# A new order for the steps of the attention loop: first-pass score units one to two groups ahead

## The chip, the cores and the metric

One core of a Trainium2 chip. A time is the device time of one execution in microseconds. The kernel before took 2101.91 us (median of 3 runs, 2101.47 to 2102.86). Engines are named as the profile names them: PE is TensorE's matmul, PEld its weight load, DVE VectorE, ACT ScalarE, POOL GpSimd, SP SyncE. L12 is line 12 of the kernel before.

## The reference, cut to what matters

```
x = L0_attn_x                                  # (16, 512, 256)
xn = layernorm(x)
q, k, v = xn @ Wq.T, xn @ Wk.T, xn @ Wv.T      # 16 heads of 16
q, k = rope(q), rope(k)
scores = where(causal, -inf, q k^T / 4)        # per sequence and head, 512 x 512
attn = softmax(scores) v  @ Wo.T
logits = xn @ router_w.T + router_bias         # 32 experts
topk of softmax(logits), 4, renormalised
ffn = sum_topk score * down(silu(gate) * up)  +  down_s(silu(xn @ sgate.T) * (xn @ sup.T))
out = x + attn + ffn
```

## The kernel before, in words

**Phase A** takes the 16 sequences one after the other: attention, the shared expert, the routing, and the scattering of each token's row to the experts' regions in DRAM. Phases B, C and D (the routed experts' blocks and the sum) come after it. The change is in phase A alone.

**One pass of phase A** does the attention of sequence b and, mixed with it, the front half of sequence b+1. Its 127 steps stand by hand in the list ORDER (L82 to L99). Every engine has a handler for the steps that concern it, and `run` (L335 to L348) has each engine walk through the same list: so the order of the list is the order of work on every engine, and in each engine's queue nothing overtakes. The list is used for sequence 0, then 14 times in a loop (Fori, L346), and for sequence 15 without the steps of a next sequence (`attention_steps(False)`, L103, made longer by `last_steps`).

The steps that matter here:
- `gate`, `up`: the shared expert's projections, 4 each (PE L954; ACT tanh L572; DVE `gth` L702 and `up` L710).
- `s1 g u`: the first pass of the scores for head group g (4 groups, 6 units each). PE makes the scores and the mask (L970, L974) in one of two PSUM units; DVE takes the row maxima out of it (L723).
- `negsplit g` (DVE L734, L735), `negT g` (PE L984, ACT L591, then two small DMAs of SP, L418): the negated maxima become rows of q_st.
- `s2 g u`: the second pass, 5 units per group. PE (L1001, L1012) writes one of the same two PSUM units, ACT takes the exponentials out (L600).
- `av g t` (PE L1029), `avT g` (DVE L744 to L757): the weighted values.
- `lnA`, `lnB`, `lnC` (DVE), `xT` (PE L919, ACT L528): layer norm and transposition of the next sequence; its x comes by a DMA of SP (L404).
- `qk j` (4 steps): PE L935; rope products on DVE, L690, L691 and L693; sum and split on POOL, L494 and L498.
- `part0 j`: ACT L548, the step of ACT between POOL's L494 and L498 of the same j.
- `vr t`: values and router (PE L944, ACT L539 and L540).
- `stack 0`, `stack 1`: 12 DMAs each of SP (L398), which put q and k of the next sequence into q_st and k_st; `s1 0 0` and `s1 2 0` wait for them (L965).
- `copy t` (ACT L580) and `scat t` (POOL L508): a token's row, 4 times, scattered by indirect DMA. `copy 2` and `copy 3` wait for the landing of `scat 0` and `scat 1` (L579).
- `down`, `oproj` (PE L1041, L1050; DVE L765), `route`, `rankA` to `rankC`, `ent2`: output and routing.

**What holds a step back.** The two PSUM units are handed out in turn over all `s1`, `s2` and the one `down 0` step of the list, and three PSUM banks over the projections (`plans`, L142 to L158). A PE step waits for the engine that emptied its unit or bank two (three) uses earlier (L897 to L912). The rope products have two buffers (rp1, rp2, by j % 2). In DVE's `qk j` and POOL's `qk j` the waits are these:

```
dve.wait_ge(pe["qk"], NCH * nb + j + 1)                  # DVE, before L690
dve.wait_ge(summed, NCH * nb + j - 1)                    # POOL's L494 of j - 2
...
pool.wait_ge(S["rope"], done("rope", nb, j))             # POOL, before L494
pool.wait_ge(part0_ready, NCH * nb + j + 1)              # between L494 and L498
...
act.wait_ge(summed, NCH * nb + j + 1)                    # ACT, before L548
```

Of the kernel before, what the change touches and what calls it, by code (L numbers as in the profile page):

```python
# [72 lines left out]
def hold(eng, passed):  # L73
# [6 lines left out]


ORDER = [  # L82
    ("rankC",), ("gate", 0), ("placeV",), ("copy", 0), ("scat", 0), ("s1", 0, 0), ("gth", 0), ("up", 0), ("s1", 0, 1),
    ("copy", 1), ("scat", 1), ("s1", 0, 2), ("gate", 1), ("s1", 0, 3), ("s1", 0, 4), ("gth", 1), ("up", 1), ("lnA",),
    ("gate", 2), ("s1", 0, 5), ("negsplit", 0), ("gth", 2), ("s1", 1, 0), ("up", 2), ("s1", 1, 1), ("copy", 2),
    ("ent2",), ("negT", 0), ("scat", 2), ("copy", 3), ("scat", 3), ("gate", 3), ("lnB",), ("lnC",), ("gth", 3), ("up", 3), ("s2", 0, 0), ("s2", 0, 1), ("s2", 0, 2), ("s1", 1, 2), ("xT", 0),
# [10 lines left out]
    ("exps",), ("stack", 1), ("down", 0), ("down", 1), ("rankA",), ("av", 3, 0), ("av", 3, 1), ("av", 3, 2),  # L97
    ("av", 3, 3), ("avT", 3), ("rankB",), ("down", 2), ("down", 3), ("oproj", 0), ("oproj", 1),
]  # L99


def attention_steps(with_next):
    return [s for s in ORDER if with_next or s[0] not in NEXT_STEPS]  # L103


def last_steps(order):


    s, piece = [], 0
    for step in order:  # L110
        s.append(step)
        if step == ("rankC",):
            s.append(("fill_rows",))
        if step[0] == "negT":
            s.append(("fill", step[1]))
        if step[0] == "s2" and step[1:] != (0, 0) and piece < GU_PIECES:
            s.append(("load_gu", piece))
            piece += 1
        if step == ("s2", NG - 1, NU2 - 1):
            s += [("load_d", k) for k in range(D_PIECES)]  # L120
    assert piece == GU_PIECES
    return s
# [12 lines left out]
NEXT_STEPS = ("lnA", "lnB", "lnC", "xT", "tables", "qk", "vr", "part0", "stack", "route", "exps", "rank", "rankA",  # L135
              "rankB")
# [29 lines left out]
def block_kernel(nc, x, wqkvr, wo, wgu_s, wd_s, bias, wgu_e, wd_e, rope_cos, rope_sin, out):  # L166
    values = nc.dram_tensor("values", ((BLANK + 1) * P, ROW), F32, kind="Internal").ap()
    sum_dram = nc.dram_tensor("sum_dram", (TOKENS, D), F32, kind="Internal").ap()
    y_dram = nc.dram_tensor("y_dram", (TOKENS * TOPK, D), F32, kind="Internal").ap()

    ctx = ExitStack()
    with ctx:
        def sb(name, shape, dt=F32, where=None):
            return (where or ctx).enter_context(nc.sbuf_tensor(name, shape, dt))

        def sem(name):
            return ctx.enter_context(nc.semaphore(name))


        ident = sb("ident", [P, P])  # L180
        identb = sb("identb", [P, P], BF16)
        iota_e = sb("iota_e", [P, E])
        counts = sb("counts", [P, E])

        we_gu = sb("we_gu", [P, E * KC * 2 * HE])
        we_d = sb("we_d", [P, E * D])
        ps_g = [ctx.enter_context(nc.psum_tensor(f"ps_g{i}", [P, 512], F32)) for i in range(3)]
        ps_u = [ctx.enter_context(nc.psum_tensor(f"ps_u{i}", [P, 2, 512], F32)) for i in range(2)]
        ps_av = ctx.enter_context(nc.psum_tensor("ps_av", [P, 512], F32))

        phase_a(nc, sb, sem, ident, identb, iota_e, counts, we_gu, we_d, ps_g, ps_u, ps_av, x, wqkvr, wgu_e, wd_e, wo, wgu_s, wd_s, bias,
                rope_cos, rope_sin, values, sum_dram)
        phase_bcd(nc, sb, sem, ident, iota_e, counts, we_gu, we_d, ps_g, ps_u, ps_av, values, sum_dram, y_dram, out)


def phase_a(nc, sb_, sem, ident, identb, iota_e, counts, we_gu, we_d, ps_g, ps_u, ps_av, x, wqkvr, wgu_e, wd_e, wo, wgu_s, wd_s, bias,
            rope_cos, rope_sin, values, sum_dram):
    stack = ExitStack()
    with stack:
        def sb(name, shape, dt=F32):  # L200
            return sb_(name, shape, dt, stack)
# [70 lines left out]
        av = sb("av", [P, SEQ])  # L272
# [5 lines left out]
        gth = sb("gth", [P, SEQ])  # L278
# [36 lines left out]
        neg_parts, tanh_done, av_out, exps, chosen_ready = \  # L315
# [11 lines left out]
            return b * TIMES[name] + k + 1  # L327

        block = stack.enter_context(nc.Block())
        body = attention_steps(True)  # L330
        tail = last_steps(attention_steps(False))

# [1164 lines left out]
```

## Time and profile before

| | |
|---|---|
| median of the runs | 2101.91 us |
| the profiled execution, its own time | 2106.95 us |
| its span, first to last instruction | 2104.9 us |
| TensorE clock granted, mean over the span | 0.935 |
| PE busy | 1787.3 us, 85% of the span |
| DVE busy | 1383.0 us, 66% |
| ACT busy | 802.7 us, 38% |
| POOL busy | 706.4 us, 34% |

Read it so: the time of an execution is a little more than its span, as it takes in what lies before the first and after the last instruction. Phase A ends with its last L765, which starts at 1452.1 us of the span. The granted clock is 1.00 at 2.4 GHz and 0.50 at 1.2 GHz.

### The profile page before, as it was taken

Reading aid. Unit: us, or ns where it says so; the run is one execution under the profiler, and the core shown is the slowest. Engines: PE = TensorE matmul, PEld = TensorE weight load, DVE = VectorE, ACT = ScalarE, POOL = GpSimd, SP = SyncE. Lnnn points to the kernel's source line nnn. Section 1 sums busy time; section 2 is a strip of 40 time slices with the busy share of each in tenths; the row PEclk is TensorE's granted clock in tenths of the full one; section 3 lists DMA queues with packets and bytes.
Section 4 is the critical chain, followed back from the end, with each engine's and each line's share of the span. In section 5 each row is a group of like instructions: output and inputs, shape, how many; then the busy total and the mean of one; then the engine's idle time right before and its main releaser. Section 6 shows DMA issues by size and latency. Waiting matters only on the chain. (4 is left out here: it accounts for less than half of the span.)

```text
span 2104.9 us, 40408 instructions
## 1 busy us (share of the span) xinstructions
PE 1787.3 (85%) x10417; PEld 1084.0 (52%) x10418; DVE 1383.0 (66%) x3462; ACT 802.7 (38%) x1667; POOL 706.4 (34%) x704
## 2 busy tenths in 40 slices
PE   5898999989999899999998999876999999999300
PEld 2354554545545445454454554533788888888200
DVE  5667667676686766866767668543566666666487
ACT  2334343343343434434344334321444444444200
POOL 5313314133141331422323214110455555555200
PEclk8999999999999999999999999966999999999755
DMA  6261642616426155162460633566555555555399
GB/s 135 60 112 33 119 59 73 110 32 119 53 79 113 38 111 75 57 123 38 101 103 29 131 44 87 96 170 187 167 166 165 164 178 171 166 172 172 123 352 325
DMA packets 171114, 253.03 MB, mean 120 GB/s; under 512 B 24757, under 2 KB 120894, under 8 KB 171072
## 3 DMA queue, kind: packets, MB, share of 16 engines
q1 hardware_dynamic: 123136, 164.14, 37.2%
q0 software_dynamic: 26112, 67.42, 9.0%
q10 hardware_dynamic: 21824, 20.98, 3.3%
q8 instruction: 18, 0.29, 0.1%
q14 instruction: 24, 0.20, 0.0%
HBM read 112.54 MB, written 92.70 MB: 98 GB/s over the span
## 5 line engine op out<-in xcount | busy, mean ns | idle before, releaser
L508 POOL DMA_INDIRECT values<-we_gu,slot x256 | 248.6, 971 | 728.6 <-ACT we_gu L580 521.0
L723 DVE TENSOR_REDUCE neg<-ps_u 128x2 f32<-128x768 f32 (+3 forms) x384 | 391.4, 1043 | 154.5 <-PE ps_u L974 150.8
L1237 POOL DMA_INDIRECT y_dram<-yb_all,xg x288 | 283.3, 984 | 225.6 <-issue 165.3
L954 PE MATMUL ps_g<-we_gu 128*128 128x512 f32 x512 | 246.0, 614 | 0.4
L970 PE MATMUL ps_u<-k_st,q_st 48*128 48x128 f32 (+3 forms) x1024 | 186.1, 401 | 56.9 <-DVE neg L723 33.4
L600 ACT ACTIVATE probs<-ps_u 128x1024 f32<-128x1024 f32 x160 | 158.9, 1021 | 152.1 <-PE ps_u L1012 151.8
L600 ACT ACTIVATE we_d<-ps_u 128x1024 f32<-128x1024 f32 x160 | 160.4, 1022 | 133.5 <-PE ps_u L1012 123.6
L1001 PE MATMUL ps_u<-q_st,k_st 50*128 50x512 f32 (+3 forms) x1024 | 165.6, 381 | 51.6 <-DMA q_st<-neg_t 15.6
L970 PEld LDWEIGHTS ps_u<-k_st,q_st 48*128 48x128 f32 x1024 | 88.3, 189 | 193.3 <-issue 78.9
L1289 PE MATMUL ps_u<-we_d,h_t 128*128 x576 | 173.6, 383 | 0.0
L572 ACT ACTIVATE we_gu<-ps_g 128x512 f32<-128x512 f32 x64 | 38.2, 597 | 328.6 <-PE ps_g L954 328.6
L1380 DVE TENSOR_SCALAR wh<-xg 128x1 f32<-128x1 f32 x288 | 44.3, 154 | 173.8 <-ACT tnh L1184 151.7
L1275 PE MATMUL ps_g<-we_gu,x_t 128*128 x576 | 150.1, 383 | 3.9 <-issue 3.9
L1001 PEld LDWEIGHTS ps_u<-q_st,k_st 50*128 50x128 f32 x1024 | 85.3, 192 | 131.1 <-ACT probs L600 37.9
L1275 PE MATMUL ps_av<-we_gu,x_t 128*128 x576 | 149.9, 383 | 1.6 <-issue 1.6
L494 POOL TENSOR_TENSOR we_d<-we_d 128x512 f32<-128x512 f32 x64 | 81.4, 1271 | 177.8 <-DVE we_d L693 174.9
L954 PEld LDWEIGHTS ps_g<-we_gu 128*128 128x128 f32 x512 | 93.5, 195 | 84.3 <-issue 77.0
L1373 DVE COPY x_t<-ps_g 128x256 f32<-128x256 f32 x288 | 120.3, 418 | 11.6 <-PE ps_g L1264 9.5
L974 PE MATMUL ps_u<-mask_qk,identb 128*128 128x128 bf16 (+1 forms) x768 | 125.8, 246 | 0.0
L1041 PE MATMUL ps_u<-w_d,hid 128*128 128x256 f32 x512 | 123.9, 397 | 1.0
L1198 ACT ACTIVATE yb_all<-ps_u 128x256 f32<-128x256 f32 x288 | 110.6, 384 | 30.9 <-PE ps_u L1289 4.6
L935 PE MATMUL ps_g<-we_gu 128*128 128x512 f32 x256 | 121.7, 598 | 0.0
(171 smaller groups left out, 2888.9 us busy)
## 6 DMA issues: line engine op xcount, KB each, us to landing
xg<-values SPq DMA_DIRECT2D x288, 129.0 KB
ys<-y_dram SPq DMA_DIRECT2D x64, 512.0 KB, 5.5
q_st<-we_gu SPq DMA_DIRECT2D x192, 128.0 KB, 6.5
k_st<-we_gu SPq DMA_DIRECT2D x192, 128.0 KB, 8.8
we_gu<-x SPq DMA_DIRECT2D x16, 512.0 KB, 9.9
xres<-x SPq DMA_DIRECT2D x16, 512.0 KB, 8.5
sum_dram<-osum SPq DMA_DIRECT2D x16, 512.0 KB, 8.1
we_gu<-wgu_e ACTq DMA_DIRECT2D x16, 512.0 KB, 5.4
```

What stands on the lines that cost most here:

```text
L508: pool.indirect_dma_start(values[:, :], bass.IndirectOffsetOnAxis(ap=slot[:, k:k + 1], axis=0), xs[:, t % 2, j, :], None).then_inc(scatter ...
L600: nc.scalar.activation(probs[g % 2][:, u, :], ps_u[env[1][step][0]][:, :, :].rearrange("p a n -> p (a n)"), ACT.Exp, scale=SCALE).then_inc ...
L723: nc.vector.tensor_reduce(neg[:, g % 2, i, :, k0:k0 + nk], ps[:, :, 0:nk * n].rearrange("p a (k n) -> p a k n", n=n), AX.X, ALU.max, negat ...
L935: ins = nc.tensor.matmul(ps[:, :], w_qkvr[:, c, lo:lo + P], xn_t[:, c, :], start=(c == 0), stop=(c == KC - 1))
L954: ins = nc.tensor.matmul(ps[:, :], w_gu[:, c, lo:lo + P], xn_t[:, c, :], start=(c == 0), stop=(c == KC - 1))
L970: nc.tensor.matmul(ps[:, a, k * n:(k + 1) * n], q_st[rows, h, i * P:(i + 1) * P], k_st[rows, h, 0:n], start=(k == 0), stop=False, skip_gro ...
L974: ins = nc.tensor.matmul(dst, identb[:], mask_qk[:].rearrange("p (o n) -> p o n", o=1).broadcast_to([P, nk, P]), start=False, stop=True, s ...
L1001: nc.tensor.matmul(ps[:, a, lo:lo + n], k_st[rows, h, kt * P:(kt + 1) * P], q_st[rows, h, kt * P:SEQ], start=(lo == 0), stop=False, skip_g ...
L1041: nc.tensor.matmul(ps[:, t // 2, (t % 2) * D:(t % 2 + 1) * D], hid[:, m, t * P:(t + 1) * P], w_d[:, m, :], start=(t % 2 == 0 and m == 0), ...
L1237: pool.indirect_dma_start(y_dram[:, :], bass.IndirectOffsetOnAxis(ap=ent[k][:, 0:1], axis=0), yb[k][:, :], None, bounds_check=TOKENS * TOP ...
L1275: ins = nc.tensor.matmul(ps_gu[s][:, 0:2 * HE], x_t[s][:, c * P:(c + 1) * P], w_gu[:, bass.ds(e, 1), c, :], start=(c == 0), stop=(c == KC ...
L1289: nc.tensor.matmul(ps_y[s][:, 0:D], h_t[s][:], w_d[:, bass.ds(e, 1), :], start=True, stop=True).then_inc(y_ps, 1)
```

## The change

ORDER is written anew. It holds the same 127 steps. The old order, without the steps of a next sequence, stays as LAST_ORDER for sequence 15; `attention_steps` goes. Nothing in a handler changes. In the new list `s1 0 0` stands ahead of `gate 0`, `s1` of a group stands up to two groups ahead of `s2`, `down 0` comes ahead of `s2 3 4`, and `part0 0` to `part0 3` come later: `part0 0` after `s1 3 5`, `part0 1` after `s2 3 1`, the other two between the last `av` steps.

```
 ORDER = [
-    ("rankC",), ("gate", 0), ("placeV",), ("copy", 0), ("scat", 0), ("s1", 0, 0), ("gth", 0), ("up", 0), ("s1", 0, 1),
-    ("copy", 1), ("scat", 1), ("s1", 0, 2), ("gate", 1), ("s1", 0, 3), ("s1", 0, 4), ("gth", 1), ("up", 1), ("lnA",),
-    ("gate", 2), ("s1", 0, 5), ("negsplit", 0), ("gth", 2), ("s1", 1, 0), ("up", 2), ("s1", 1, 1), ("copy", 2),
-    ("ent2",), ("negT", 0), ("scat", 2), ("copy", 3), ("scat", 3), ("gate", 3), ("lnB",), ("lnC",), ("gth", 3), ("up", 3), ("s2", 0, 0), ("s2", 0, 1), ("s2", 0, 2), ("s1", 1, 2), ("xT", 0),
-    ("xT", 1), ("xT", 2), ("s1", 1, 3), ("xT", 3), ("s1", 1, 4), ("s2", 0, 3), ("vr", 0), ("qk", 0), ("vr", 1),
-    ("s1", 1, 5), ("negsplit", 1), ("part0", 0), ("s2", 0, 4), ("qk", 1), ("negT", 1), ("s1", 2, 0),
-    ("s1", 2, 1), ("av", 0, 0), ("av", 0, 1), ("part0", 1), ("s1", 2, 2), ("s2", 1, 0), ("av", 0, 2), ("av", 0, 3),
-    ("s1", 2, 3), ("s1", 2, 4), ("s1", 2, 5), ("avT", 0), ("qk", 2), ("s2", 1, 1),
-    ("s2", 1, 2), ("negsplit", 2), ("s2", 1, 3), ("part0", 2), ("qk", 3), ("s2", 1, 4), ("negT", 2),
-    ("s1", 3, 0), ("s1", 3, 1), ("part0", 3), ("av", 1, 0), ("av", 1, 1), ("av", 1, 2),
-    ("av", 1, 3), ("s1", 3, 2), ("s2", 2, 0), ("s1", 3, 3), ("vr", 2), ("s1", 3, 4), ("s2", 2, 1),
-    ("avT", 1), ("s2", 2, 2), ("s2", 2, 3), ("vr", 3), ("s1", 3, 5), ("negsplit", 3), ("route",),
-    ("s2", 2, 4), ("negT", 3), ("av", 2, 0), ("av", 2, 1), ("av", 2, 2), ("av", 2, 3), ("s2", 3, 0),
-    ("s2", 3, 1), ("avT", 2), ("stack", 0), ("s2", 3, 2), ("s2", 3, 3), ("rank",), ("s2", 3, 4),
-    ("exps",), ("stack", 1), ("down", 0), ("down", 1), ("rankA",), ("av", 3, 0), ("av", 3, 1), ("av", 3, 2),
-    ("av", 3, 3), ("avT", 3), ("rankB",), ("down", 2), ("down", 3), ("oproj", 0), ("oproj", 1),
+    ("placeV",), ("s1", 0, 0), ("rankC",), ("gate", 0), ("s1", 0, 1), ("s1", 0, 2), ("gth", 0), ("gate", 1),
+    ("s1", 0, 3), ("s1", 0, 4), ("copy", 0), ("scat", 0), ("up", 0), ("s1", 0, 5), ("s1", 1, 0), ("gth", 1),
+    ("negsplit", 0), ("up", 1), ("s1", 1, 1), ("s1", 1, 2), ("copy", 1), ("negT", 0), ("lnA",), ("gate", 2),
+    ("gth", 2), ("s1", 1, 3), ("scat", 1), ("copy", 2), ("gate", 3), ("s1", 1, 4), ("up", 2), ("copy", 3), ("gth", 3),
+    ("s2", 0, 0), ("s2", 0, 1), ("lnB",), ("lnC",), ("up", 3), ("s2", 0, 2), ("s2", 0, 3), ("xT", 0), ("xT", 1),
+    ("s1", 1, 5), ("ent2",), ("s2", 0, 4), ("xT", 2), ("xT", 3), ("negsplit", 1), ("s1", 2, 0), ("s1", 2, 1),
+    ("av", 0, 0), ("s1", 2, 2), ("negT", 1), ("s1", 2, 3), ("av", 0, 1), ("av", 0, 2), ("s1", 2, 4), ("s1", 2, 5),
+    ("scat", 2), ("scat", 3), ("qk", 0), ("s2", 1, 0), ("negsplit", 2), ("qk", 1), ("s2", 1, 1), ("av", 0, 3),
+    ("avT", 0), ("s2", 1, 2), ("qk", 2), ("s2", 1, 3), ("s1", 3, 0), ("qk", 3), ("s2", 1, 4), ("s1", 3, 1),
+    ("negT", 2), ("s1", 3, 2), ("av", 1, 0), ("s1", 3, 3), ("av", 1, 1), ("s1", 3, 4), ("s1", 3, 5), ("part0", 0),
+    ("vr", 0), ("negsplit", 3), ("s2", 2, 0), ("vr", 1), ("s2", 2, 1), ("av", 1, 2), ("negT", 3), ("s2", 2, 2),
+    ("av", 1, 3), ("s2", 2, 3), ("avT", 1), ("vr", 2), ("s2", 2, 4), ("vr", 3), ("s2", 3, 0), ("s2", 3, 1),
+    ("part0", 1), ("av", 2, 0), ("s2", 3, 2), ("route",), ("av", 2, 1), ("stack", 0), ("s2", 3, 3), ("av", 2, 2),
+    ("av", 2, 3), ("down", 0), ("s2", 3, 4), ("down", 1), ("avT", 2), ("exps",), ("rank",), ("av", 3, 0),
+    ("av", 3, 1), ("part0", 2), ("av", 3, 2), ("part0", 3), ("av", 3, 3), ("down", 2), ("down", 3), ("rankA",),
+    ("avT", 3), ("stack", 1), ("rankB",), ("oproj", 0), ("oproj", 1),
+
+LAST_ORDER = [
...
 ]
-
-
-def attention_steps(with_next):
-    return [s for s in ORDER if with_next or s[0] not in NEXT_STEPS]
...
-        body = attention_steps(True)
-        tail = last_steps(attention_steps(False))
+        body, tail = ORDER, last_steps(LAST_ORDER)
```

## Rows read from the trace of the kernel before

**Rows 1.** Two stretches: length, busy per engine (instructions), granted clock, DMA share, GB/s

```profile
138.42:1352.58 1214.16, 1118.59 (x6833) 589.91 (x6832) 852.65 (x1820) 489.83 (x700) 359.92 (x336) 0.98 0.42 80
661.83:747.16 85.33, 78.71 (x489) 41.42 (x488) 60.90 (x130) 34.91 (x50) 25.73 (x24) 1.00 0.43 81
```

**Rows 2.** PE in order of time: start, length, engine, line, operands

```profile
652.33 2.36 PE L1029 MATMUL ps_av<-probs,v_pad 128*32 128x512 f32 x32
654.62 3.72 PE L1041 MATMUL ps_u<-w_d,hid 128*128 128x256 f32 x16
658.18 3.62 PE L1050 MATMUL ps_u<-w_o,attn_t 128*128 128x256 f32 x16
661.63 1.88 PE L954 MATMUL ps_g<-we_gu 128*128 128x512 f32 x4
663.44 0.44 PE L970 MATMUL ps_u<-k_st,q_st 48*128 48x128 f32 x4
...
664.04 1.88 PE L954 MATMUL ps_g<-we_gu 128*128 128x512 f32 x4
665.85 0.50 PE L970 MATMUL ps_u<-k_st,q_st 48*128 48x256 f32 x4
...
666.61 0.45 PE L970 MATMUL ps_u<-k_st,q_st 48*128 48x384 f32 x2
...
682.06 0.50 PE L1001 MATMUL ps_u<-q_st,k_st 50*128 50x512 f32 x2
...
682.70 0.50 PE L1001 MATMUL ps_u<-q_st,k_st 50*128 50x512 f32 x2
...
722.00 1.14 PE L944 MATMUL ps_g<-we_gu 128*128 128x288 f32 x4
723.06 0.50 PE L970 MATMUL ps_u<-k_st,q_st 48*128 48x512 f32 x2
725.61 0.40 PE L984 MATMUL ps_g<-ident_r,neg_p 128*8 128x128 f32 x4 [1.07 <-DVE neg_p L735]
```

**Rows 3.** ACT, POOL and DVE at the rope steps, same columns

```profile
726.05 0.59 ACT L591 ACTIVATE neg_t<-ps_g 8x512 fp32r<-8x512 f32 x1 [0.45 <-PE ps_g L984]
...
695.60 0.63 ACT L548 ACTIVATE we_gu<-we_d 128x512 fp32r<-128x512 f32 x1 [2.41 <-POOL we_d L494]
...
696.38 1.27 POOL L498 TENSOR_TENSOR we_gu<-we_d,we_gu 128x512 fp32r<-128x512 f32 x1 [0.89 <-ACT we_gu L548]
...
712.82 1.28 POOL L494 TENSOR_TENSOR we_d<-we_d 128x512 f32<-128x512 f32 x1 [0.19 <-POOL we_gu L498]
...
691.84 0.69 DVE L690 TENSOR_TENSOR we_d<-ps_g,we_gu 128x512 f32<-128x512 f32 x1 [2.56 <-PE ps_g L935]
...
694.00 1.23 DVE L723 TENSOR_REDUCE neg<-ps_u 128x2 f32<-128x1024 f32 x1
```

**Rows 4.** The DMAs of one stack 0 (L398), 642.7 to 650.5: issue ns, starts, landing

```profile
L398 SPq DMA_DIRECT2D q_st<-we_gu x6: 593/598/604, 642.8 to 646.0; - x6
L398 SPq DMA_DIRECT2D k_st<-we_gu x6: 594/596/608, 646.6 to 649.8; - x6
...
DMA to landing us min/median/max: 3.3/5.4/7.5
```

**Rows 5.** PE after a long wait, and at the lower clock, in order of time

```profile
65.41 0.79 PE L970 MATMUL ps_u<-k_st,q_st 48*128 48x256 f32 x4 [7.11 <-DVE neg L723]
...
1395.44 0.69 PE L970 MATMUL ps_u<-k_st,q_st 48*128 48x128 f32 x4
...
1396.60 0.80 PE L970 MATMUL ps_u<-k_st,q_st 48*128 48x256 f32 x4
...
1397.87 1.08 PE L1029 MATMUL ps_av<-we_d,v_pad 128*32 128x512 f32 x4
```

**Rows 6.** Two stretches that each begin where a long wait of PE ended

```profile
65.41:71.60 6.19, 6.19 (x16) 3.25 (x17) 5.71 (x21) 2.13 (x3) 1.29 (x2) 0.50 0.02 7
1388.59:1399.40 10.81, 10.32 (x48) 4.53 (x52) 5.67 (x7) 2.63 (x3) 0.00 (x0) 0.50 0.61 189
```

More of the change, by code:

```diff
@@ L82 @@
 ORDER = [
+    ("placeV",), ("s1", 0, 0), ("rankC",), ("gate", 0), ("s1", 0, 1), ("s1", 0, 2), ("gth", 0), ("gate", 1),
+    ("s1", 0, 3), ("s1", 0, 4), ("copy", 0), ("scat", 0), ("up", 0), ("s1", 0, 5), ("s1", 1, 0), ("gth", 1),
+    ("negsplit", 0), ("up", 1), ("s1", 1, 1), ("s1", 1, 2), ("copy", 1), ("negT", 0), ("lnA",), ("gate", 2),
+    ("gth", 2), ("s1", 1, 3), ("scat", 1), ("copy", 2), ("gate", 3), ("s1", 1, 4), ("up", 2), ("copy", 3), ("gth", 3),
[9 rows of a table added]
+    ("av", 2, 3), ("down", 0), ("s2", 3, 4), ("down", 1), ("avT", 2), ("exps",), ("rank",), ("av", 3, 0),
+    ("av", 3, 1), ("part0", 2), ("av", 3, 2), ("part0", 3), ("av", 3, 3), ("down", 2), ("down", 3), ("rankA",),
+    ("avT", 3), ("stack", 1), ("rankB",), ("oproj", 0), ("oproj", 1),
+]
+LAST_ORDER = [
     ("rankC",), ("gate", 0), ("placeV",), ("copy", 0), ("scat", 0), ("s1", 0, 0), ("gth", 0), ("up", 0), ("s1", 0, 1),
-    ("copy", 1), ("scat", 1), ("s1", 0, 2), ("gate", 1), ("s1", 0, 3), ("s1", 0, 4), ("gth", 1), ("up", 1), ("lnA",),
+    ("copy", 1), ("scat", 1), ("s1", 0, 2), ("gate", 1), ("s1", 0, 3), ("s1", 0, 4), ("gth", 1), ("up", 1),
     ("gate", 2), ("s1", 0, 5), ("negsplit", 0), ("gth", 2), ("s1", 1, 0), ("up", 2), ("s1", 1, 1), ("copy", 2),
-    ("ent2",), ("negT", 0), ("scat", 2), ("copy", 3), ("scat", 3), ("gate", 3), ("lnB",), ("lnC",), ("gth", 3), ("up", 3), ("s2", 0, 0), ("s2", 0, 1), ("s2", 0, 2), ("s1", 1, 2), ("xT", 0),
[10 rows of a table removed]
-    ("exps",), ("stack", 1), ("down", 0), ("down", 1), ("rankA",), ("av", 3, 0), ("av", 3, 1), ("av", 3, 2),
-    ("av", 3, 3), ("avT", 3), ("rankB",), ("down", 2), ("down", 3), ("oproj", 0), ("oproj", 1),
-]
-def attention_steps(with_next):
-    return [s for s in ORDER if with_next or s[0] not in NEXT_STEPS]
+    ("ent2",), ("negT", 0), ("scat", 2), ("copy", 3), ("scat", 3), ("gate", 3), ("gth", 3), ("up", 3), ("s2", 0, 0),
[8 rows of a table added]
+    ("down", 3), ("oproj", 0), ("oproj", 1),
+]
 def last_steps(order):
```

8 rows, old and new, of the table LAST_ORDER are left out of this document.

## The prediction

> **What bounds the kernel now.** I read the stretches first, then the timelines. The loop's 14 passes run from one L765 (the last addition of a pass) at 138.42 us to another at 1352.58: 1214.16 us, 86.73 a pass, PE busy 92% of it [rows 1]. A pass at full clock takes 85.33, with PE busy for 78.71 and DVE for 60.90. So PE sets the pace, and what it loses are many short waits, 6.6 us of idle time in a pass (85.33 - 78.71). The mean pass is 1.4 us longer than the clean one because the granted clock falls now and then (0.98 against 1.00).
>
> The PE timeline gives the length of a step without a wait, from its start to the next start [rows 2]: `gate` 1.81 (661.63 to 663.44), and `up` and `qk` have the same four matmuls over 512 columns; `vr` 1.06; the four `av` steps of a group 2.29 (652.33 to 654.62); two `down` 3.56; both `oproj` 3.45; `s1` 0.60 for unit 0 and 0.76 for unit 1; `s2` 0.64 for unit 0. For a whole group I estimate 3.65 for `s1` (six units between 0.5 and 0.76) and 3.3 for `s2`; 0.4 for `negT` and `rank`, 0.3 for `xT`. The sum of a pass: 12 x 1.81 + 4 x 1.06 + 4 x (2.29 + 3.65 + 3.3 + 0.4 + 0.3) + 4 x 1.78 + 3.45 + 0.4 = 76.7. A pass loses 85.33 - 76.7 = 8.6 to waits: the idle time, and the refilling of PE's pipeline after each wait.
>
> **What the change removes.** A PSUM unit is emptied by DVE after `s1` (1.23 us for the widest piece [rows 3]) and by ACT after `s2`. The old list often puts three or four score units in a row, so PE waits for the emptying. The new list puts a projection or an `av` between them through the first half, and keeps `s1` a group or two ahead, so that the chain negsplit, negT, SP's small DMAs, `s2` lies under other work. I followed the four queues step by step, and in the new list nearly all of these 8.6 us go. Moved and costing nothing: `copy` and `scat` (POOL has nothing else there until `qk 0`), `route` and `rankA` (DVE is ahead of PE then), `down 0` (its unit is free again long before), `stack 1` (it lands some 15 us ahead of `s1 2 0` of the next pass), and sequence 15, whose list is the old one.
>
> **What it adds: a wait at `qk 3`.** This decides the case. DVE's `qk 3` may overwrite its rope buffer only when POOL's L494 of j=1 has read it. POOL works in order: L494 of j=1 stands behind L498 of j=0, which needs ACT's `part0 0`. In the old list `part0 0` comes before `s2 0 4`, three projections before `qk 3` is wanted. In the new list it stands in ACT's queue behind `s2 1 4` and `negT 2`, steps that PE does after its own `qk 3`. So DVE stands still at `qk 3`, and behind it in DVE's queue are the maxima of `s1 3 1` to `3 5`. From PE's start of `negT 2` as zero: ACT starts L591 at 0.44 [rows 2, 3] and `part0 0` at about 1.0; that ends at 1.6 (0.63); L498 starts 0.15 later and takes 1.27, to 3.05; L494 of j=1 follows 0.19 later and takes 1.28, to 4.5; DVE's three products take 2.16 (691.84 to 694.00), from 4.6 to 6.75; the maximum of `s1 3 1` takes 1.23, to 8.0 [rows 3]. Only then is the unit free for `s1 3 3`. PE meanwhile has `negT 2`, `s1 3 2` and `av 1 0`, 1.85 in all. **PE waits 6.15 us in each pass.** Below and above: each of the terms is a row, so 5.5 to 7.
>
> **A second, small one at the pass's end.** `part0 1` now comes after `s2 3 1`, and `stack 0` after that, while `s1 0 0` is the first step of the next pass. From PE's start of `s2 3 1`: ACT has taken out both units at 1.95, `part0 1` ends at 2.6, L498 at 4.0, SP's first DMA goes out at 4.1, and the last lands 14.5 later (from 642.8 to 649.8 + 7.5 [rows 4]), at 18.6. PE's own steps to the end of the pass: 0.64 + 2.0 + 2 x 2.29 + 7.1 + 0.4 + 3.45 = 18.2. A wait of 0.45; the cover is gone altogether, so each us that the DMAs take longer is a us of the pass. Between 0 and 2.
>
> **In the first half** I take 1.0: `copy 3` stands ahead of `s2 0 0` in ACT's queue and waits for `scat 1` to land, and `lnA` waits for x, which SP now sends off behind `stack 1`; both come out close to when PE wants `s2 0 2`. No less than 0, and at most 3.3, half of PE's idle time in a pass of before [rows 1].
>
> **What the clock takes.** No pass of the loop before has a wait of 6 us. The nearest rows: after a wait of 7.11 us in sequence 0 the granted clock was 0.50 (1.2 GHz) for another 6.19 us of work; after a long wait in sequence 15, with score steps and `av` behind it, for 10.81 [rows 5, 6]. At that clock `s1` units 0 and 1 took 1.16 and 1.27 (1395.44, 1396.60, 1397.87) instead of 0.60 and 0.76: 44% of such time is lost. I take 6.19 us, as that wait is nearest in length to 6.15: 2.7 us a pass. Bounds: 0, if the clock stays up, and 4.8 by the 10.81. The other falls I leave as they are, 1.4.
>
> The Trainium skill (TensorE: Matmul & The Clock Gate, Terms) puts the penalty at the throttled time multiplied by one minus the granted share, which is half of it here, against the 44% of rows 5. By the page the term would be 3.1, and the forecast some 5 us higher.
>
> **The sum.** A new pass: 76.7 + 6.15 + 0.45 + 1.0 = 84.3 at full clock, 1.0 better than the clean pass of before; with 2.7 and 1.4 it is 88.4, against 86.73: 1.7 more. Fourteen times, +23.4. Sequence 0's pass also uses the new list: its 7.11 us wait (the maximum of `s1 0 5` behind `lnA` in DVE's queue [rows 5]) is covered by steps that PE can now do first, but `gate 0` comes behind the late first `stack 0`, at half clock some 3.6: -3.5, between -7 and +3.6. Altogether +20 us. Against the profiled execution that is 2106.95 to 2127; the median of the runs is 5 us under that execution, and from it the forecast is **2121 us**.
>
> **The rivals.**
> - *Faster: the clock does not suffer at the new wait.* Place: the steps behind `s1 3 3`. Then a pass is 84.3 + 1.4 = 85.7, 1.0 less than before; 14 x -1.03 - 3.5 = -18, 2084 us. It decides as soon as the clock costs less than 1.0 us a pass on top of the other falls. For it: the `vr` steps come soon after, and a wait of 1.07 in every pass of before [rows 2] does no harm in the clean pass. Against it: both long waits of rows 5 and 6. 0.20.
> - *The other falls go.* The full-array projections are spread more evenly, so the falls that cost 1.4 a pass before might vanish: 84.3 + 2.7 = 87.0, 0.3 more than before, 2102 us: no change. For it: the mean pass of before loses to them with waits of about 1 us alone [rows 1, 2]. Against it: the clean pass has the same waits and clock 1.00, and the new list has a run of some 11 us by the step lengths (from `s2 0 2` to `s1 2 5`) without a projection. The Trainium skill (TensorE: Matmul & The Clock Gate, A second HAM failure mode: psum-queue depth-cycling) says that short idle times between groups, when PSUM is handed round, make the clock swing; by that rule this rival would be the likeliest. The mean pass agrees and the clean pass does not. 0.10.
> - *The first half is worse.* `copy 3` and `lnA` meet `stack 1`, the x loads and the scatters on the DMA queues: 2 us more a pass, 2150 us. For it: `stack 1` now goes out at the pass's end. 0.13.
> - *The wait at `qk 3` isn't there*, because I misread the chain: 78.2 + 1.4 = 79.6, 2121 - 14 x 8.8 = 1998 us. Against it are the quoted waits. 0.05.
>
> **How the numbers follow.** The forecast has 0.50; 0.02 is left for what I don't see. 0.2% is 4.2 us and about what a measurement can tell. Faster: 0.20 and 0.05, with some of the second rival and of the forecast's lower tail, less where the first one falls short: 0.26. Same: most of the second rival and the edge of the forecast: 0.11. Slower: 0.63. The range takes in the first rival and the bound of 4.8 for the clock: 2082 to 2150. The likeliest case alone would be 2108 to 2140.
>
> **What would show it.** Right: in each pass DVE idle for some 5 us ahead of L690 with POOL's L494 as releaser, PE waiting about 6 us at L970 for DVE's L723, the granted clock at 0.50 after that, PE's other waits mostly gone, and a short wait of L970 for `stack 0` at the pass's start. Wrong: no long wait at L970, clock 1.00 behind it, or long waits of PE for ACT in the first half.

## The result and the profile after

| | before | after |
|---|---|---|
| median of 10 runs, us | 2101.9 | 2146.71 (2138.99 to 2158.41) |
| ratio | 1 | 1.0216, interval 1.0188 to 1.0245 |
| profiled execution, us | 2106.95 | 2145.8 |
| its span | 2104.9 | 2144.0 |

The kernel is 2.2% slower: 44.8 us by the medians, 39.1 by the spans of the two profiled executions. In the code after, lines behind the lists stand 11 lower: what was L970, L1001, L723, L690, L494, L498, L548 is L981, L1012, L734, L701, L505, L509, L559.

The stretches of the profile after, with the columns of [rows 1]: first the 14 passes, then one pass of them, and in it the wait of PE at `qk 3` and the work behind it; last the work behind the same wait of the pass before.

```profile
132.16:1394.56 1262.40, 1157.22 (x6833) 581.27 (x6834) 873.67 (x1820) 487.88 (x699) 359.43 (x336) 0.93 0.40 77
765.02:855.83 90.81, 82.94 (x490) 41.60 (x492) 62.43 (x131) 34.96 (x50) 25.68 (x24) 0.92 0.40 76
816.34:821.98 5.64, 0.01 (x3) 0.00 (x1) 3.35 (x5) 0.00 (x0) 2.09 (x2) 0.67 0.01 3
821.98:828.48 6.50, 6.50 (x24) 2.64 (x24) 4.47 (x6) 0.00 (x0) 0.00 (x0) 0.50 0.00 0
729.59:739.50 9.91, 9.91 (x34) 4.42 (x34) 4.36 (x6) 1.81 (x5) 0.00 (x0) 0.50 0.00 0
```

The passes take 1262.40 us instead of 1214.16 [rows 1]: 90.17 a pass, 48.2 more in all. Sequence 0's part ahead of them gives 6.3 back (132.16 against 138.42), what comes behind them 2.9 (749.44 against 752.32 us). Now read the busy column: the same 6833 instructions keep PE busy for 1157.22 us instead of 1118.59. PE's idle time in the loop has grown by 9.6 us only (105.2 against 95.6), its busy time by 38.6, with the granted clock at 0.93 instead of 0.98. So in the net the new list has little more idle time than the old one, with one long wait in the place of many short ones, and most of the net loss lies in work at half clock behind waits. What the long wait costs by itself, experiment 1 shows.

The waits: PE in the 14 passes, then DVE in the pass from 765.02 (us in total, times, longest).

```profile
PE ps_u L981 <- DVE neg L734: 78.8, 14, 5.6
PE ps_u L1012 <- DVE neg L734: 21.2, 26, 1.8
PE ps_u L981 <- DMA k_st<-we_gu: 1.7, 2, 1.4
PE ps_u L1012 <- ACT we_d L611: 1.1, 6, 0.2
...
DVE we_d L701 <- POOL we_d L505: 5.7, 1, 5.7
```

PE's waits have moved, not gone: one of 5.6 us in each pass, and two short ones in the first half of most passes, instead of many of at most 1.4. The timeline of the same pass (start, length, engine, line, operands, idle time before and who ended it): two rows of the first half, then the chain at `qk 3`, engine by engine.

```profile
782.30 1.40 DVE L665 BATCH_NORM_STATS2 stats<-we_gu 128x6 f32<-128x256 f32 x4 [2.65 <-DMA we_gu<-x]
...
786.33 0.51 PE L1012 MATMUL ps_u<-q_st,k_st 50*128 50x512 f32 x2 [1.61 <-DVE neg L734]
...
814.09 0.48 PE L995 MATMUL ps_g<-ident_r,neg_p 128*8 128x128 f32 x4
814.69 0.44 PE L981 MATMUL ps_u<-k_st,q_st 48*128 48x384 f32 x2
...
815.28 1.06 PE L1040 MATMUL ps_av<-probs,v_pad 128*32 128x512 f32 x8
821.98 0.69 PE L981 MATMUL ps_u<-k_st,q_st 48*128 48x384 f32 x2 [5.63 <-DVE neg L734]
...
822.92 1.51 PE L1040 MATMUL ps_av<-probs,v_pad 128*32 128x384 f32 x8
...
814.70 0.59 ACT L602 ACTIVATE neg_t<-ps_g 8x512 fp32r<-8x512 f32 x1
815.19 0.61 ACT L559 ACTIVATE we_gu<-we_d 128x512 fp32r<-128x512 f32 x1
...
815.95 1.26 POOL L509 TENSOR_TENSOR we_gu<-we_d,we_gu 128x512 fp32r<-128x512 f32 x1 [8.07 <-ACT we_gu L559]
817.17 1.26 POOL L505 TENSOR_TENSOR we_d<-we_d 128x512 f32<-128x512 f32 x1
...
818.54 0.69 DVE L701 TENSOR_TENSOR we_d<-ps_g,we_gu 128x512 f32<-128x512 f32 x1 [5.73 <-POOL we_d L505]
...
820.70 2.09 DVE L734 TENSOR_REDUCE neg<-ps_u 128x4 f32<-128x1024 f32 x2
```

ACT does `negT 2` (L602) and only then `part0 0` (L559, 815.19); POOL, idle for 8.07 us until then, does L509 and L505; DVE stands still for 5.73 us at `qk 3` (L701) and takes the maxima only after it; PE's `s1 3 3` starts at 821.98, 7.89 us after `negT 2` (814.09). In the first half, on top, DVE waits 2.65 for x in `lnA`, and PE, 4 us later, for the maxima behind it.

Sequence 0 has the same wait, as it uses the new list too:

```profile
98.28 0.69 PE L981 MATMUL ps_u<-k_st,q_st 48*128 48x384 f32 x2 [5.74 <-DVE neg L734]
```

### The profile page after: what moved, and what is told of

Read it like the earlier page. It is cut to its first block and busy times, and to the rows that moved or that the text cites. A ratio compares the mean times of both kernels' runs of the same rounds, so it can differ in the third digit from the quotient of the medians.

```text
span 2144.0 us, 40379 instructions
## 1 busy us (share of the span) xinstructions
PE 1821.6 (85%) x10417; PEld 1070.7 (50%) x10418; DVE 1406.9 (66%) x3462; ACT 801.6 (37%) x1667; POOL 705.9 (33%) x704
## 5 line engine op out<-in xcount | busy, mean ns | idle before, releaser
L734 DVE TENSOR_REDUCE neg<-ps_u 128x2 f32<-128x768 f32 (+3 forms) x384 | 388.4, 1041 | 101.7 <-PE ps_u L985 96.7
L981 PE MATMUL ps_u<-k_st,q_st 48*128 48x128 f32 (+3 forms) x1024 | 196.2, 421 | 110.5 <-DVE neg L734 88.5
L965 PE MATMUL ps_g<-we_gu 128*128 128x512 f32 x512 | 256.1, 625 | 0.0
L509 POOL TENSOR_TENSOR we_gu<-we_d,we_gu 128x512 fp32r<-128x512 f32 x64 | 82.1, 1283 | 523.9 <-ACT we_gu L559 523.9
L981 PEld LDWEIGHTS ps_u<-k_st,q_st 48*128 48x128 f32 x1024 | 91.9, 196 | 278.5 <-DVE neg L734 176.0
L1012 PE MATMUL ps_u<-q_st,k_st 50*128 50x512 f32 (+3 forms) x1024 | 167.6, 385 | 25.7 <-DVE neg L734 22.3
L1012 PEld LDWEIGHTS ps_u<-q_st,k_st 50*128 50x128 f32 x1024 | 84.4, 191 | 176.9 <-issue 124.2
L946 PE MATMUL ps_g<-we_gu 128*128 128x512 f32 x256 | 122.3, 600 | 0.0
L1275 PE MATMUL ps_g<-ident,xg 128*128 128x128 f32 x576 | 110.8, 274 | 9.0 <-DMA xg<-values 9.0
## 6 DMA issues: line engine op xcount, KB each, us to landing
sum_dram<-osum SPq DMA_DIRECT2D x16, 512.0 KB, 10.1
```

What stands on the lines that cost most here:

```text
L734: nc.vector.tensor_reduce(neg[:, g % 2, i, :, k0:k0 + nk], ps[:, :, 0:nk * n].rearrange("p a (k n) -> p a k n", n=n), AX.X, ALU.max, negat ...
L946: ins = nc.tensor.matmul(ps[:, :], w_qkvr[:, c, lo:lo + P], xn_t[:, c, :], start=(c == 0), stop=(c == KC - 1))
L965: ins = nc.tensor.matmul(ps[:, :], w_gu[:, c, lo:lo + P], xn_t[:, c, :], start=(c == 0), stop=(c == KC - 1))
L981: nc.tensor.matmul(ps[:, a, k * n:(k + 1) * n], q_st[rows, h, i * P:(i + 1) * P], k_st[rows, h, 0:n], start=(k == 0), stop=False, skip_gro ...
L1012: nc.tensor.matmul(ps[:, a, lo:lo + n], k_st[rows, h, kt * P:(kt + 1) * P], q_st[rows, h, kt * P:SEQ], start=(lo == 0), stop=False, skip_g ...
```

## Experiments

The theory: `part0 0` behind `negT 2` in ACT's queue makes the long wait, and half clock behind it takes the rest. Against it stand: the new list is slow for other reasons (its first half, or the alternation itself), or the wait's own idle time is all of it. For each kernel I cut its 14 passes at four step starts of PE and give the mean: A from `s1 0 0` to `negT 2`, B to `s1 3 3`, C to `s2 3 1`, D to the next `s1 0 0`.

```
kernel                      A      B      C      D    pass
after                   47.85   7.89  15.51  18.94   90.19
e1_part0_early          48.03   2.20  12.14  19.02   81.39
e2_lna_late             50.20   7.89  15.23  18.96   92.28
e3_filled_wait          48.22   7.89  12.14  18.92   87.17
e5_all_part0_early      45.58   2.21  12.14  18.90   78.83
e6_vr_in_the_run        48.06   2.21  12.80  18.90   81.97
```

**1. One step back: `part0 0` early.** From the kernel after:

```
-    ("avT", 0), ("s2", 1, 2), ("qk", 2), ("s2", 1, 3), ("s1", 3, 0), ("qk", 3), ("s2", 1, 4), ("s1", 3, 1),
-    ("negT", 2), ("s1", 3, 2), ("av", 1, 0), ("s1", 3, 3), ("av", 1, 1), ("s1", 3, 4), ("s1", 3, 5), ("part0", 0),
+    ("avT", 0), ("s2", 1, 2), ("part0", 0), ("qk", 2), ("s2", 1, 3), ("s1", 3, 0), ("qk", 3), ("s2", 1, 4), ("s1", 3, 1),
+    ("negT", 2), ("s1", 3, 2), ("av", 1, 0), ("s1", 3, 3), ("av", 1, 1), ("s1", 3, 4), ("s1", 3, 5),
```

> The changed kernel with one step moved back: part0 0 stands ahead of qk 2 instead of behind s1 3 5. Theory (the wait at qk 3 and the clock that it costs are most of the loss): the 5.6 us wait of PE at s1 3 3 goes, and with it the low clock behind it (some 3.3 us), about 9 us in each of 15 passes: 2146.7 - 130, about 2015 us, faster than before. Rival 1 (the wait only moves, as DVE is the next bound): half of it or less, 2080 to 2120. Rival 2 (the loss is in the first half, where lnA waits for x): at most 20 us, 2125 to 2147.

Measured: 2018.95 us, ratio 0.9615 (0.9563 to 0.9666), 0.9412 of the kernel after. The wait is gone (B 7.89 to 2.20), and so is the time behind it (C 15.51 to 12.14): one step in another place of ACT's queue is worth 8.8 us a pass, 5.7 of waiting and 3.4 of clock, with 0.2 back in A. PE's waits in one pass are those of the first half, and the stretch of that pass (columns of [rows 1]) shows full clock:

```profile
PE ps_u L1012 <- DVE neg L734: 2.2, 2, 1.8
```

```profile
695.53:776.60 81.07, 78.70 (x490) 40.03 (x490) 62.30 (x130) 34.97 (x50) 25.90 (x24) 1.00 0.45 85
```

**2. The same step late in the old list.** From the kernel before, `part0 0`, `part0 1` and `part0 2` moved behind `negT 2`:

```
-    ("s1", 1, 5), ("negsplit", 1), ("part0", 0), ("s2", 0, 4), ("qk", 1), ("negT", 1), ("s1", 2, 0),
-    ("s1", 2, 1), ("av", 0, 0), ("av", 0, 1), ("part0", 1), ("s1", 2, 2), ("s2", 1, 0), ("av", 0, 2), ("av", 0, 3),
+    ("s1", 1, 5), ("negsplit", 1), ("s2", 0, 4), ("qk", 1), ("negT", 1), ("s1", 2, 0),
+    ("s1", 2, 1), ("av", 0, 0), ("av", 0, 1), ("s1", 2, 2), ("s2", 1, 0), ("av", 0, 2), ("av", 0, 3),
...
-    ("s2", 1, 2), ("negsplit", 2), ("s2", 1, 3), ("part0", 2), ("qk", 3), ("s2", 1, 4), ("negT", 2),
+    ("s2", 1, 2), ("negsplit", 2), ("s2", 1, 3), ("qk", 3), ("s2", 1, 4), ("negT", 2), ("part0", 0), ("part0", 1), ("part0", 2),
```

> The kernel before with three steps moved: part0 0, part0 1 and part0 2 stand behind negT 2, as in the changed kernel part0 0 does. Theory: the wait at qk 3 appears in the old order too; PE waits 3.5 to 4.5 us a pass at s1 3 2, and loses 0 to 3 us more to the clock: 2101.9 + 50 to 110, 2150 to 2210 us. Rival (the wait belongs to the new order of the score units, not to part0): within 10 us of before.

Measured: 2209.21 us, ratio 1.0484 (1.0436 to 1.0533), so about 102 us, 7 a pass. One pass's waits of PE and DVE (lines as in the kernel before):

```profile
PE ps_u L970 <- DVE neg L723: 4.8, 3, 3.5
...
DVE we_d L690 <- POOL we_d L494: 6.3, 1, 6.3
```

The wait of DVE for POOL belongs to the place of `part0`, in the old list as in the new one: before, L690 waited for PE alone (38.1 us in the 14 passes, the longest 3.8; one of them stands in [rows 3]). It costs the old list 7 us a pass, the new one 8.8.

**3. The wait filled with work.** From the kernel after, six extra matmuls of 128 x 512 whose result nobody reads, ahead of `av 1 1`; the wait for DVE stays:

```
+                if (g, kt) == (1, 0) and (("vr", 0), 0) in env[0]:
+                    spare = bank_of(("vr", 0), 0, env)
+                    for _ in range(6):
+                        nc.tensor.matmul(spare[:, :], w_qkvr[:, 0, 0:P], xn_t[:, 0, :], start=True, stop=True,
+                                         skip_group_check=True)
```

> The changed kernel, with 6 more matmuls of 128 x 512 (some 5.4 us of PE, their result is not used) between av 1 0 and s1 3 3, where PE waits 5.6 us. It adds work that the reference doesn't need and leaves nothing out. Theory (the low clock behind the wait costs some 3.3 us a pass by itself): PE is busy through the wait, the granted clock stays at 1.00 behind it, 2146.7 - 45, about 2100 us, although the kernel does more work. Rival (the clock behind the wait costs nothing that other waits don't hide): 2140 to 2155.

Measured: 2103.49 us, ratio 0.9983 (0.9967 to 0.9999), by the medians 43 us under the kernel after (45 by the spans of the profiled executions), with more work in it. PE in order of time, at the place of the wait:

```profile
787.51 1.06 PE L1040 MATMUL ps_av<-probs,v_pad 128*32 128x512 f32 x8
788.50 5.42 PE L1047 MATMUL ps_g<-we_gu 128*128 128x512 f32 x12
794.21 0.44 PE L981 MATMUL ps_u<-k_st,q_st 48*128 48x384 f32 x2 [0.29 <-DVE neg L734]
...
794.80 0.85 PE L1040 MATMUL ps_av<-probs,v_pad 128*32 128x384 f32 x8
```

`s1 3 3` starts as late as before (B is 7.89 in both), but then takes 0.44 instead of 0.69, and C is 12.14 instead of 15.51. So the 3.4 us are the clock's, and nothing else of the list's. This settles the rival that the clock does not suffer.

**4. The first half: `lnA` later.** From the kernel after, `lnA` from behind `negT 0` to behind `s2 0 1`:

```
-    ("negsplit", 0), ("up", 1), ("s1", 1, 1), ("s1", 1, 2), ("copy", 1), ("negT", 0), ("lnA",), ("gate", 2),
+    ("negsplit", 0), ("up", 1), ("s1", 1, 1), ("s1", 1, 2), ("copy", 1), ("negT", 0), ("gate", 2),
...
-    ("s2", 0, 0), ("s2", 0, 1), ("lnB",), ("lnC",), ("up", 3), ("s2", 0, 2), ("s2", 0, 3), ("xT", 0), ("xT", 1),
+    ("s2", 0, 0), ("s2", 0, 1), ("lnA",), ("lnB",), ("lnC",), ("up", 3), ("s2", 0, 2), ("s2", 0, 3), ("xT", 0), ("xT", 1),
```

> The changed kernel with lnA moved behind s2 0 1, right ahead of lnB, so that DVE does not stand at lnA until x has landed. Theory (the first half is the term that was mis-sized, 1.0 us forecast): DVE's wait of 2.6 us and PE's waits at s2 0 0 and s2 0 1 (1.9 us) go, and with them the short falls of the clock in the first half; some 2.5 us a pass, 2146.7 - 36, about 2110 us; the 5.6 us wait stays. Rival (PE only waits later for what lnB and lnC delay): 2140 to 2150.

Measured: 2186.61 us, ratio 1.0388 (1.0363 to 1.0413): slower, and the expectation missed by far. The short waits at `s2 0 0` and `s2 0 1` went as expected, but now what `xT` reads was late: PE waits at L930 for DVE's L689. The total of PE's waits in one pass is about the same, 7.4 against 7.7 us. The place is what changed. First the waits of that pass, then PE in order of time behind the new one, then the stretches ahead of the fall of the clock and in it.

```profile
PE ps_u L981 <- DVE neg L734: 5.6, 1, 5.6
PE ps_g L930 <- DVE we_gu L689: 1.8, 1, 1.8
```

```profile
814.86 0.76 PE L930 MATMUL ps_g<-ident,we_gu 128*128 128x128 f32 x4 [1.75 <-DVE we_gu L689]
...
819.20 0.80 PE L981 MATMUL ps_u<-k_st,q_st 48*128 48x256 f32 x4
```

```profile
814.86:816.60 1.74, 1.74 (x12) 1.00 (x12) 1.74 (x5) 0.71 (x2) 0.00 (x0) 0.99 0.00 0
816.60:823.40 6.80, 6.80 (x35) 3.22 (x34) 3.59 (x9) 1.58 (x3) 3.64 (x4) 0.50 0.16 58
```

A wait of 1.75 us ahead of the stretch of scores and `av` without a projection is followed by 6.8 us at 0.50, in every pass; in the kernel after, with the wait ahead of projections (786.33), the clock fell in this part of the pass in 6 of the 14 passes, for 3.4 us each. A grew by 2.35. That the missing projections make the difference is not shown; experiment 6 puts two of them into that stretch.

**5. All four `part0` early.** From experiment 1: `part0 1` behind `negT 2`, `part0 2` behind `s1 3 5`, `part0 3` behind `s2 2 1`, and `stack 0` right behind `negT 3`.

```
-    ("negT", 2), ("s1", 3, 2), ("av", 1, 0), ("s1", 3, 3), ("av", 1, 1), ("s1", 3, 4), ("s1", 3, 5),
-    ("vr", 0), ("negsplit", 3), ("s2", 2, 0), ("vr", 1), ("s2", 2, 1), ("av", 1, 2), ("negT", 3), ("s2", 2, 2),
+    ("negT", 2), ("part0", 1), ("s1", 3, 2), ("av", 1, 0), ("s1", 3, 3), ("av", 1, 1), ("s1", 3, 4), ("s1", 3, 5), ("part0", 2),
+    ("vr", 0), ("negsplit", 3), ("s2", 2, 0), ("vr", 1), ("s2", 2, 1), ("part0", 3), ("av", 1, 2), ("negT", 3), ("stack", 0), ("s2", 2, 2),
```

> e1 with the other three part0 steps earlier as well (part0 1 behind negT 2, part0 2 behind s1 3 5, part0 3 behind s2 2 1) and stack 0 right behind negT 3, so that both stacks, and x behind them, go out some 7 to 10 us earlier. Theory (x lands too late for lnA as it queues behind stack 1): DVE's wait of 2.9 us at lnA and PE's waits at s2 0 0 and s2 0 1 (2.2 us) go, the stretch from s1 0 0 to negT 2 falls from 48.0 to between 45 and 46.5 us, and the stretch from s2 3 1 to the next s1 0 0 no longer waits for stack 0 (18.8 to 18.3); 2 to 3 us a pass, 2019 - 35, about 1985 us. Rival (the first stretch is long because the clock falls in its 11 us without a projection, whatever x does): that stretch stays at 47 to 48, 2005 to 2015 us.

Measured: 1984.44 us, ratio 0.9451 (0.9435 to 0.9467): the fastest of all, 5.5% under the kernel before. Twelve of the 14 passes take 78.6. One stretch of nearly the whole loop, and PE's waits in it:

```profile
130.00:1240.00 1110.00, 1101.96 (x6858) 564.40 (x6858) 850.99 (x1849) 487.44 (x703) 363.19 (x337) 1.00 0.47 88
```

```profile
PE ps_u L1012 <- ACT we_d L611: 3.6, 14, 0.7
PE ps_u L981 <- DVE neg L734: 2.5, 1, 2.5
```

What I had not foreseen is where it came from. D was to shrink and did not: it is 18.78 in nearly every pass of all these kernels, so `stack 0` was never late enough to cost. A shrank by 2.4, because x came in time: DVE's L665 waited for x in 13 of the 14 passes after (30.4 us) and has no such wait here. The x loads stand behind `stack 1` in SP's queue, and in the kernel after SP waits 9.2 us for POOL's L509, the step that each `part0` feeds, in the pass from 765.02; here no such wait is left. Experiment 1, with the other three `part0` still late, has both: 9.2 in the pass shown, and 30.5 us of L665's waits for x in the loop. The four moves were made together; which of them is worth what is not shown.

**6. A cover taken away.** From experiment 5, `vr 0` behind `av 0 0` and `vr 1` behind `av 0 1`, to break up the stretch of scores and `av` without projections:

```
-    ("av", 0, 0), ("s1", 2, 2), ("negT", 1), ("s1", 2, 3), ("av", 0, 1), ("av", 0, 2), ("s1", 2, 4), ("s1", 2, 5),
+    ("av", 0, 0), ("vr", 0), ("s1", 2, 2), ("negT", 1), ("s1", 2, 3), ("av", 0, 1), ("vr", 1), ("av", 0, 2), ("s1", 2, 4), ("s1", 2, 5),
...
-    ("vr", 0), ("negsplit", 3), ("s2", 2, 0), ("vr", 1), ("s2", 2, 1), ("part0", 3), ("av", 1, 2), ("negT", 3), ("stack", 0), ("s2", 2, 2),
+    ("negsplit", 3), ("s2", 2, 0), ("s2", 2, 1), ("part0", 3), ("av", 1, 2), ("negT", 3), ("stack", 0), ("s2", 2, 2),
```

> e5 with vr 0 and vr 1 moved into the run of score and av steps that has no projection (vr 0 behind av 0 0, vr 1 behind av 0 1). Rival of e5 (falls of the clock come from the run itself): fewer falls, 1 us a pass less than e5 or 15 us, while the first stretch grows by the 2.1 us of the two steps and the one behind s1 3 3 shrinks by as much. Theory (they come from PE's waits in front of the run, which e5 removes): the same time as e5 within 8 us.

Measured: 2029.08 us, ratio 0.9667 (0.9649 to 0.9684): 45 us slower than experiment 5, and both expectations missed. PE in order of time at the place that the two steps had left, and two passes, one after the other (columns of [rows 1]):

```profile
835.00 0.50 PE L1012 MATMUL ps_u<-q_st,k_st 50*128 50x512 f32 x2 [0.74 <-DVE neg L734]
...
836.06 0.50 PE L1012 MATMUL ps_u<-q_st,k_st 50*128 50x512 f32 x2 [0.34 <-DVE neg L734]
...
838.24 0.79 PE L1012 MATMUL ps_u<-q_st,k_st 50*128 50x384 f32 x4
```

```profile
701.02:781.36 80.34, 78.91 (x490) 40.12 (x489) 60.27 (x130) 34.74 (x50) 25.90 (x24) 1.00 0.43 82
781.36:864.51 83.15, 81.76 (x489) 41.40 (x488) 60.27 (x130) 35.07 (x50) 25.89 (x24) 0.96 0.45 86
```

`s2 2 0` and `s2 2 1` now follow `s1 3 4` and `s1 3 5` directly and wait for the maxima, 1.1 us in each pass; a pass at full clock takes 80.34 instead of 78.60. And in 7 of the 14 passes the clock falls behind these waits, for 2.8 us more (83.15). 14 x 1.74 + 7 x 2.8 = 44. The falls come in about every second pass. Why not in each, I can't say: PE's waits are the same in both.

## Why the prediction was right and wrong

**Right: the place and the cause.** The chain ACT, POOL, DVE, PE runs as written: `s1 3 3` came 7.89 us after `negT 2`, forecast 8.0. Experiments 1 and 2 show the cause from both sides. The moves costed at nothing show up in none of PE's waits in the loop. The direction was right too, and 2146.7 lies inside the range, near its upper end; +20 us was forecast and +44.8 came.

**Wrong: the size of a pass.** 90.2 us against 88.4; 14 x 1.8 is 25 us. By its terms:

| term of a pass | forecast | measured | from |
|---|---|---|---|
| steps without waits | 76.7 | 78.6 | experiment 5 |
| wait at `qk 3` | 6.15 | 5.7 | B, 7.89 - 2.20 |
| clock behind it | 2.7 | 3.4 | C, 15.51 - 12.14 |
| first half, with other falls of the clock | 1.0 + 1.4 | 2.4 | A, 47.85 - 45.47 (A of twelve passes of experiment 5) |
| wait for `stack 0` | 0.45 | 0.1 | 1.7 us in 14 passes |

The step that failed is the first term, **the sum of the step lengths**. It was put together from single steps, 76.7, and so the forecast let the new list win back 8.6 us of waits from the clean pass; there were only 6.7 to win (85.33 - 78.6). 78.71, PE's busy time in the clean pass, stood in [rows 1] and would have given 90.4. I explained the difference away as refilling behind waits. It is not: experiment 5 has hardly a wait left (0.3 us in a pass of 78.6). About 1.0 of the 1.9 is `av`: a group took 2.29 where its four steps stood in a row [rows 2], but a first `av` alone between scores takes 1.00 (741.54 to 742.54) and the second 0.79 (743.29 to 744.08). PE in order of time in experiment 5:

```profile
741.54 1.06 PE L1040 MATMUL ps_av<-we_d,v_pad 128*32 128x512 f32 x8
742.54 0.50 PE L1012 MATMUL ps_u<-q_st,k_st 50*128 50x384 f32 x4
...
743.29 0.85 PE L1040 MATMUL ps_av<-we_d,v_pad 128*32 128x384 f32 x8
744.08 0.50 PE L1012 MATMUL ps_u<-q_st,k_st 50*128 50x384 f32 x4
...
744.83 0.86 PE L1040 MATMUL ps_av<-we_d,v_pad 128*32 128x256 f32 x16
745.62 1.99 PE L1052 MATMUL ps_u<-w_d,hid 128*128 128x256 f32 x8
```

With the last two at 0.79 that group is 2.58; the four groups of that pass take 10.1 instead of 9.2. The rest is eight of the twelve projections at 1.86 or 1.87 instead of 1.81, and tenths elsewhere.

Two other terms missed for the same reason. At `qk 3` the chain was right (7.89 against 8.0), but PE's own steps ahead of the wait took 2.20 (B of experiment 1) instead of 1.85. At the pass's end PE's steps took 18.78 (D) instead of 18.2, which covers nearly all of the wait for `stack 0`. It is luck that the errors of the wait, the clock and `stack 0` (0.45 too much, 0.7 too little, 0.35 too much) cancel, and so is the agreement of the 2.4: PE's short waits in the first half come to 1.5 a pass (21.2 us in 14) instead of 1.0, and what is left for the clock is 0.9 instead of 1.4.

**The clock's term** was near in kind: behind the wait shown, 6.50 us at 0.50 (forecast 6.19) cost 2.82 in C, which is 43% (forecast 44%). The mean is larger because in 4 of the 14 passes the low clock lasts on, as in the last stretch of the first fence (9.91 us; C 16.65, 4.5 more than 12.14).

The Trainium skill (TensorE: Matmul & The Clock Gate, Terms) puts the penalty at about half of the throttled time when the clock is halved. By that rule an estimate for these two is 3.25 and 4.95, against 2.82 and 4.5 measured; the trace stays below it. A single step shows a smaller loss as well: `s1 3 3` with its mask took 0.94 there (821.98 to 822.92) and 0.59 at full clock in experiment 3 (794.21 to 794.80), so 37% of its time was lost.

**The rest of the difference.** Sequence 0's part came out at -6.3 instead of -3.5. Here the forecast put a term at nothing without a reason: it charged the wait at `qk 3` to the 14 passes of the loop, but sequence 0 uses the new list too and has it (5.74 at 98.28); in experiment 1, without it, its part ends 6.2 us earlier (the next `s1 0 0` at 127.34 instead of 133.50). So the rest of sequence 0's part gained about 12 us, far more than the 3.5, and it is luck that the sum comes near. The two things that the forecast did count went its way: the wait of 7.1 for the maxima is gone, and the wait for the first `stack 0` grew from 4.4 to 7.6. What lies behind the loop came out at -2.9, which the forecast did not have. Where the rest of the 12 and the 2.9 come from stays open. The profiled execution of before was 5 us above its median, that of after 1 us under its own. So 25 - 2.8 - 2.9 + 6 = 25, which within rounding is what lies between 2121 (2121.8 by the forecast's own sum) and 2146.7.

**The rivals.** "The clock does not suffer" fell by experiment 3. "The wait isn't there" fell by the waits. "The first half is worse" names about the measured time, but for a wrong reason: the first half and the other falls cost 2.4, as forecast, not 2 us more; PE's wait there is at `s2 0 0` and comes through DVE's `lnA`, as x lands late, and not through ACT's `copy 3`. "The other falls go" did not happen after, but did in experiment 5, where the short waits went with them. The Trainium skill (TensorE: Matmul & The Clock Gate, A second HAM failure mode: psum-queue depth-cycling) tells of a kernel in which short idle times while PSUM is handed round make the clock swing. Experiments 5 and 6 agree with it (clock 1.00 with 0.3 us of waits a pass; with 0.74 and 0.34 in each pass a fall in 7 of 14), and the clean pass of [rows 1], with its waits of about 1 us, does not.

## What to carry to other kernels

Where several engines work through lists in a fixed order, follow a moved step through each in-order queue behind it: here one ACT step of 0.6 us, 13 steps later in the list, cost 8.8 us a pass through POOL, DVE and PE, and moved back it turned a loss of 2% into a gain of 4%. For the bound of a loop take the busy time of a clean pass from the profile, not a sum of single steps, and charge a long wait of PE with the low clock behind it (here 5.7 and 3.4). Count how often a new wait comes: here 15 times, not 14. Before a step is moved away, ask what it covered where it stood.

## What the runs showed of the hardware

More work can take less time: experiment 3 gives PE 5.42 us more in each pass and is 43 us faster than the kernel after.

Waits of about the same length can cost the clock more in another place: PE's waits in a pass came to 7.7 us in the kernel after and to 7.4 in experiment 4, yet the granted clock over the whole execution was 0.905 and 0.888. The place is not all of it, as in experiment 6 the same waits in the same place came with a fall in 7 of 14 passes.

A DVE operation of this kernel took three times as long when a POOL operation had started just before it. Two L761 of the same shape, the second 0.17 us behind the start of POOL's L509 (DVE, then POOL, in the trace after), then one of experiment 5 that started 0.04 us ahead of L509:

```profile
843.51 0.43 DVE L761 TENSOR_TENSOR attn<-av,rden 128x256 f32<-128x256 f32 x1
...
849.85 1.39 DVE L761 TENSOR_TENSOR attn<-av,rden 128x256 f32<-128x256 f32 x1
...
849.68 1.27 POOL L509 TENSOR_TENSOR we_gu<-we_d,we_gu 128x512 fp32r<-128x512 f32 x1 [0.81 <-ACT we_gu L559]
...
722.07 0.42 DVE L761 TENSOR_TENSOR attn<-av,rden 128x256 f32<-128x256 f32 x1
722.11 1.51 POOL L509 TENSOR_TENSOR we_gu<-we_d,we_gu 128x512 fp32r<-128x512 f32 x1 [1.78 <-ACT we_gu L559]
```

So it is not enough that both work at once: all 15 L761 of the trace after that started behind L509 took 1.39 and ended 0.28 behind it, while 14 of experiment 5 that started 0.04 us ahead of it took 0.42, and there L509 took 1.51 instead of 1.27. In these rows the operation that starts second is the one that takes longer. It shows in none of PE's waits here, and no run was made to test it.
